# Preparation of a graph network: features in pieces, unrolled first tables, staggered split, relation rows later

## The edit

The features are loaded in four pieces, each with its own semaphore; the row of ones lies in `xaT` itself, so that the first tables are made from `xaT` without a staging copy. Their loop is unrolled and rotates over six PSUM banks, and the middle part of `a3` is made by VectorE instead of ScalarE. The weights of layer 0 and the first indices are loaded on ScalarE's queue, those of the later layers with the late loads. `agg` is zeroed by GpSimd at the start, and `place_i` lies in `b3` instead. `split_rows` is staggered by one group, in all five layers. `last_type` and `rel_sb` are made, and `x_rows` loaded, ahead of the third message layer instead of in the preparation.

```diff
-    LATE = 2 + LAYERS + 4 * RLAYERS
-    LOADED = 16 * 4
-    FIRST_LOADED = 16 * (1 + 3 * LAYERS)
+    PIECES = -(-NG // 2)
+    LATE = 2 + LAYERS + 4 * RLAYERS + 3 * (LAYERS - 1)
+    LOADED = 16 * 2
+    FIRST_LOADED = 16 * 3
...
-        place_i = agg[0:PAIRS, :, :]...
+        place_i = b3[0:PAIRS, :, :, :]...
+        first_ps = [bank[:, :].rearrange("p (w d) -> p w d", d=2 * D)
+                    for bank in (step_ps[0], step_ps[1], pre[0], pre[1], found, sums)]
...
 @block.sync
-            sp.dma_start(xaT[0:D, :], xT).then_inc(first_loaded, 16)
-            for l in range(LAYERS):
-                (w_ij_all of layer l: three loads on first_loaded)
-            (chunk_dst, dst_sb, src_sb, src_last, all on loaded)
+            for k in range(PIECES):
+                part_of = slice(2 * k * GN, min(2 * (k + 1) * GN, NP))
+                sp.dma_start(xaT[0:D, part_of], xT[:, part_of]).then_inc(xT_loaded[k], 16)
+            (chunk_dst on chunk_loaded, src_last on last_loaded, src_sb and dst_sb on loaded)
...
+            for l in range(1, LAYERS):
+                late += [(w_ij_all of layer l: the three loads)]
...
-            for b in range(BUFFERS):
-                load_indices(M, b, b, src)
...
             sp.dma_start(base_dram.rearrange("(p a) -> p a", a=2), window_base[:, :]).then_inc(range_stored, 16)
+            sp.wait_ge(rows_made, 2)
+            sp.dma_start(row_dram.rearrange("(p a) e -> p (a e)", a=2), row_f).then_inc(rows_stored, 16)
             sp.wait_ge(range_stored, 32)
             (loads of range_row and base_bc)
-            sp.wait_ge(rows_made, 2)
-            (store of row_dram)
...
-            sp.wait_ge(rel_rows_made, 1)
-            sp.dma_start(xres[:, :, :], x_rows.rearrange("(w p) d -> p w d", p=P)).then_inc(x_loaded, 16)
 @block.gpsimd
+            pool.memset(agg[:, :, :], 0.0).then_inc(agg_zeroed, 1)
 @block.scalar
-            with act.Fori(0, NG) as j:
-                msg_tables(None, j, j)
-            act.wait_ge(first_loaded, FIRST_LOADED)
+            def first_tables(j):
+                for s, (a, b) in enumerate(HALF):
+                    u = 2 * j + s
+                    act.wait_ge(ab_done, u + 1)
+                    (b_rows, then a3[..., 0:D], from first_ps[u % 6]; no a_mid here)
+                act.wait_ge(b_copied, 2 * j + 4)
+                (store to msg_table[0] on msg_stored)
+            (three loads of w_ij_all, layer 0; four loads of idx; col_ps from col_id)
+            for j in range(NG):
+                first_tables(j)
...
                 act.wait_ge(found_done, NCH * l + 1)
-                with act.Fori(0, NG) as j:
-                    (hi of group j; wait split_rest; mid of group j)
+                act.wait_ge(places_stored, 16)
+                take_hi(0)
+                with act.Fori(0, NG - 1) as j:
+                    take_hi(j + 1)
+                    take_mid(j)
+                take_mid(NG - 1)
...
             set_weights(LAYERS - 1)
+            act.wait_ge(rel_rows_made, 1)
+            act.dma_start(xres[:, :, :], x_rows.rearrange("(w p) d -> p w d", p=P)).then_inc(x_loaded, 16)
 @block.tensor
+            pe.wait_ge(first_loaded, FIRST_LOADED)
+            for j in range(NG):
+                pe.wait_ge(xT_loaded[j // 2], 16)
+                pe.wait_ge(ones_made, 2 + j // 2)
+                for s, (a, b) in enumerate(HALF):
+                    u = 2 * j + s
+                    if u >= len(first_ps):
+                        pe.wait_ge(b_copied, u - len(first_ps) + 3)
+                        pe.wait_ge(a_rested, u - len(first_ps) + 3)
+                    for w in range(a, b):
+                        last = nc.tensor.matmul(first_ps[u % len(first_ps)][:, w - a, :],
+                                                xaT[0:D + 1, (j * GROUP + w) * P:(j * GROUP + w + 1) * P],
+                                                w_ij_all[:, 0, :], start=True, stop=True)
+                    last.then_inc(ab_done, 1)
...
-            with pe.Fori(0, NG) as j:
-                msg_tables(j, w_ij_all[:, 0, :], staged=xT_staged)
 @block.vector
+            nc.vector.memset(w_ij_all[D:D + 1, :, D:], 0.0).then_inc(ones_made, 1)
+            for k in range(PIECES):
+                nc.vector.memset(xaT[D:D + 1, 2 * k * GN:min(2 * (k + 1) * GN, NP)], 1.0).then_inc(ones_made, 1)
...
-            (stage_x and the looped first_tables with the staging copy)
+            def first_tables(j):
+                (wait a_lo; a_rest of both halves from first_ps; copy to the mid part; subtract to the lo part)
+            for j in range(NG):
+                first_tables(j)
-            dve.wait_ge(loaded, LOADED)
+            dve.wait_ge(chunk_loaded, 16)
             (window_range and window_base)
+            dve.wait_ge(last_loaded, 16)
             (src_last and row_f)
+            (place_i, moved here from behind the picks)
+            dve.wait_ge(loaded, LOADED)
             (candidate and picks; dst_rel and the ready rows, as before)
-            dve.wait_ge(late_loaded, 16 * LATE)
-            (last_type and rel_sb)
             for q in range(2):
                 build_mask(q, 1)
-            dve.wait_ge(places_stored, 16)
-            nc.vector.memset(agg[:, :, :], 0.0).then_inc(agg_zeroed, 1)
...
 def split_rows(l):
-                (in a loop: rest of group j, then lo of group j)
+                take_rest(0)
+                with dve.Fori(0, NG - 1) as j:
+                    take_rest(j + 1)
+                    take_lo(j)
+                take_lo(NG - 1)
...
             split_rows(LAYERS - 1)
+            dve.wait_ge(late_loaded, 16 * LATE)
+            (last_type and rel_sb)
             make_rel_weights()
```

More of the change, by code:

```diff
@@ L160, in gnn_kernel @@
         rel_rows = [rel_buffer[:, k, :] for k in range(GROUP)]
-        place_i = agg[0:PAIRS, :, :].rearrange("p w d -> p (w d)")[:, 0:CHUNK].bitcast(I16)
+        place_i = b3[0:PAIRS, :, :, :].rearrange("p k w d -> p (k w d)")[:, 0:2 * CHUNK].bitcast(I16)
         chunk_dst = rel_buffer[0:PAIRS, :, :].rearrange("p k d -> p (k d)")[:, 0:2 * CHUNK].bitcast(I32) \
@@ L216, in gnn_kernel @@
         setup_dve = sem("setup_dve")
+        setup_act = sem("setup_act")
+        ones_made = sem("ones_made")
         rows_made = sem("rows_made")
@@ L255, in gnn_kernel @@
         agg_zeroed = sem("agg_zeroed")
-        xT_staged = sem("xT_staged")
+        xT_loaded = [sem(f"xT_loaded{k}") for k in range(PIECES)]
+        chunk_loaded = sem("chunk_loaded")
+        last_loaded = sem("last_loaded")
         ab_done = sem("ab_done")
@@ L432, in _ @@
         def _(sp):
-            sp.dma_start(xaT[0:D, :], xT).then_inc(first_loaded, 16)
-            for l in range(LAYERS):
[L436 to L439, removed]
+            for k in range(PIECES):
+                part_of = slice(2 * k * GN, min(2 * (k + 1) * GN, NP))
+                sp.dma_start(xaT[0:D, part_of], xT[:, part_of]).then_inc(xT_loaded[k], 16)
+            sp.dma_start(chunk_dst[:, :, :], dst_rows.rearrange("(p a) e -> p a e", a=2)).then_inc(chunk_loaded, 16)
+            sp.dma_start(src_last, src_rows.rearrange("(p a) e -> p (a e)", a=2)).then_inc(last_loaded, 16)
+            sp.dma_start(src_sb[:, :], src).then_inc(loaded, 16)
             sp.dma_start(dst_sb[:, :], dst).then_inc(loaded, 16)
-            sp.dma_start(src_sb[:, :], src).then_inc(loaded, 16)
-            sp.dma_start(src_last, src_rows.rearrange("(p a) e -> p (a e)", a=2)).then_inc(loaded, 16)
             sp.wait_ge(const_pool, 1)
@@ L450, in _ @@
             late += [(b_upd_all[:, l:l + 1], upd_b[l, :].unsqueeze(1)) for l in range(LAYERS)]
+            for l in range(1, LAYERS):
+                late += [(w_ij_all[0:D, l, 0:D], msg_w[l, 0:D, :]),
+                         (w_ij_all[0:D, l, D:], msg_w[l, D:2 * D, :]),
+                         (w_ij_all[D:D + 1, l, 0:D], msg_b[l:l + 1, :])]
             for r, (ba, co, ws, bi) in enumerate([(bases1, coef1, wself1, bias1),
@@ L521, in _ @@
             sp.dma_start(base_bc[:, :], base_dram.unsqueeze(0).to_broadcast([P, NCH])).then_inc(range_loaded, 16)
-            sp.wait_ge(rows_made, 2)
-            sp.dma_start(row_dram.rearrange("(p a) e -> p (a e)", a=2), row_f).then_inc(rows_stored, 16)
             sp.wait_ge(rows_stored, 16)
@@ L664, in root @@
                 act.activation(rstd[:, :], var[:, :], ACT.Sqrt, bias=eps_col[:, :]).then_inc(std_done, 1)
-            with act.Fori(0, NG) as j:
-                msg_tables(None, j, j)
-            act.wait_ge(first_loaded, FIRST_LOADED)
+            def first_tables(j):
+                for s, (a, b) in enumerate(HALF):
+                    u = 2 * j + s
+                    act.wait_ge(ab_done, u + 1)
+                    act.activation(b_rows[:, j * GROUP + a:j * GROUP + b, :], first_ps[u % len(first_ps)][:, 0:b - a, D:],
+                                   ACT.Copy).then_inc(b_copied, 1)
```

(88 more changed lines are left out.)

## The computation

```python
# three times (L = 3)
m_in = concatenate([x[dst], x[src], edge_attr], axis=1)
m = relu(m_in @ msg_w[l] + msg_b[l])
agg = segment_sum(m, dst)
x = relu(concatenate([x, agg], axis=1) @ upd_w[l] + upd_b[l])
# then
x = layernorm(x0 + x)
# twice
W = einsum('rb,bio->rio', coef, bases)           # 8 relations from 4 bases
h = segment_sum(einsum('ni,rio->rno', h, W)[etype, src], dst) + h @ wself + bias
# then
x = layernorm(x + h)
```

## The kernel as it stood

| | |
|---|---|
| median of 3 runs | 8840.75 us (8839.05 to 8842.48) |
| profiled execution's own time | 8841.43 us |
| its span | 8839.6 us |
| PE, PEld, DVE, ACT, POOL busy | 85%, 68%, 74%, 33%, 73% |
| POOL, gathers of `msg_table` | 4104, mean 949 ns |
| POOL, gathers of `rel_table` | 2736, mean 947 ns |
| chain that ended last | POOL 42%, PE 27%, issue 20%, DVE 5% |
| split, one group: ACT L723 and L725, DVE L1308 and L1311 | 562 and 576 ns, 616 and 624 ns |
| `rel_sb` from `src_sb` (DVE L1218) | 1793 ns |

### Profiler output for the unedited kernel

One profiled execution on the slowest core, in us unless ns is written; L12 is line 12 of the kernel. 1 busy time (PEld: TensorE's weight loads), 2 busy tenths in 40 slices (PEclk: granted clock), 3 DMA queues, 4 the chain that ended last, 5 costly groups with the idle time before them and its releaser, 6 DMA issues.

```text
span 8839.6 us, 217409 instructions
## 1 busy us (share of the span) xinstructions
PE 7545.4 (85%) x68964; PEld 6015.6 (68%) x68965; DVE 6518.1 (74%) x9686; ACT 2916.8 (33%) x3763; POOL 6488.6 (73%) x6855
## 2 busy tenths in 40 slices
PE   6888888878888888888888887888888888888887
PEld 5777777767777776666677765666666666666666
DVE  6776777767766777766677767777888778888887
ACT  3444434444443443444444442111111122222222
POOL 5777777767777776777777775777777767777776
PEclk9999999999999999999999998888899888888888
DMA  4333333323333333333333331222222211111111
GB/s 94 74 72 72 73 73 72 73 67 73 72 72 72 72 74 68 70 75 77 76 77 74 79 79 34 43 43 43 39 38 43 43 38 35 35 35 35 35 34 33
DMA packets 716266, 527.72 MB, mean 60 GB/s; under 512 B 315359, under 2 KB 518212, under 8 KB 715942
## 3 DMA queue, kind: packets, MB, share of 16 engines
q0 software_dynamic: 218880, 224.57, 13.8%
q1 hardware_dynamic: 457576, 268.92, 12.4%
q10 hardware_dynamic: 39648, 32.12, 1.1%
HBM read 490.74 MB, written 32.62 MB: 59 GB/s over the span
## 4 chain that ended last, share of the span: by engine, by line
POOL 42%; PE 27%; issue 20%; DVE 5%; DVEq 2%; DMA 2%; ACT 2%; POOLq 0%; ACTq 0%; SPq 0%
POOL gath L566 42%; PE found L811 15%; PE pre L827 3%; PE sums L802 3%; PE pre L794 2%; DVEq L426 1%; PE x_sums L802 1%; PE step_ps L951 1%; DMA gath<-rel_table,idx 1%; PE pre L864 1%; DVE picked L1040 1%; DVE hot L1060 1%; DVE mask L1033 0%; DMA gath<-msg_table,idx 0%; PE step_ps L893 0%
## 5 line engine op out<-in xcount | busy, mean ns | idle before, releaser
L566 POOL DMA_INDIRECT gath<-msg_table,idx x4104 | 3894.9, 949 | 1409.8 <-issue 1305.7
L811 PE MATMUL found<-b,mask 128*128 128x256 bf16 x38220 | 4449.5, 278 | 455.5 <-DVE picked L1040 411.3
L811 PEld LDWEIGHTS found<-b,mask 128*128 128x128 bf16 x38220 | 3789.4, 102 | 1442.7 <-issue 619.4
L566 POOL DMA_INDIRECT gath<-rel_table,idx x2736 | 2590.9, 947 | 919.1 <-issue 896.4
L1033 DVE TENSOR_TENSOR mask<-col_ps,row 128x1664 bf16<-128x1664 f32 x982 | 1849.2, 1883 | 201.9 <-DMA row<-row_dram 201.3
L802 PEld LDWEIGHTS sums<-m,hot 128*128 128x128 f32 x7840 | 998.4, 199 | 300.6 <-issue 189.7
L1060 DVE TENSOR_TENSOR hot<-col_ps,dst_rel 128x1024 fp32r<-128x1024 f32 x980 | 1190.7, 1215 | 12.8 <-PE sums L802 12.3
L802 PE MATMUL sums<-m,hot 128*128 128x128 f32 x7840 | 1112.4, 287 | 62.8 <-issue 37.2
L827 PE MATMUL pre<-w_e_diag,attr 128*128 (+1 forms) x1176 | 713.5, 691 | 421.2 <-issue 404.3
L616 ACT ACTIVATE apart<-places,minus_place 128x1024 bf16<-128x1024 int16 x588 | 675.3, 1148 | 993.9 <-DMA places<-place_dram 834.3
L749 ACT ACTIVATE pre<-gath 128x512 f32 (+1 forms) x392 | 235.8, 602 | 1879.1 <-SPq L485 1002.1
(11 more groups left out here) (135 smaller groups left out, 4621.8 us busy)
## 6 DMA issues: line engine op xcount, KB each, us to landing
places<-place_dram SPq DMA_DIRECT2D x588, 256.0 KB
gath<-msg_table,idx POOLq DMA_INDIRECT x4104
row<-row_dram SPq DMA_DIRECT2D x982, 64.0 KB
gath<-rel_table,idx POOLq DMA_INDIRECT x2736
attr<-in_edge_attr SPq DMA_DIRECT2D x588, 64.0 KB
rel_table<-rel_buffer ACTq DMA_DIRECT2D x98, 256.0 KB
idx<-in_src SPq DMA_DIRECT2D x588, 4.0 KB
idx<-rel_sb SPq DMA_DIRECT2D x392, 4.0 KB
```

Source lines behind the costliest of these rows:

```text
L566: pool.indirect_dma_start(gath[:, b * TILES + u, :], None, table, bass.IndirectOffsetOnAxis(ap=idx[b][:, u:u + 1], axis=0)).then_inc(S["ga ...
L811: last = nc.tensor.matmul(found[:, 0:wins * D], mask[q][:, i, :], b3[:, k, CANDIDATES * i:CANDIDATES * i + wins, :].rearrange("p w d -> p ...
```

## On the chip

The kernel needs nearly the same time, 0.21% less.

The kernel after takes 8821.78 us (median of 13 runs, 8817.74 to 8827.25) against 8840.63 us for the kernel before beside it (8837.88 to 8844.43): a ratio of 0.9979, 95% interval 0.9971 to 0.9987, or 18.9 us less. The profiled execution took 8822.78 us, its span is 8820.9 us.

The account below looks back on a forecast made before the run. GpSimd's gathers, one per 1.25 us and at most 28 ahead, were taken to bound the kernel. Gains of 23 us (gather 29), 3.5 (first relation layer) and 1 (other splits) gave 8840.75 - 27.5, about 8813 us, range 8802 to 8828.

Parts of the forecast that it names:

- The first start: In the preparation: 3.4 us per table group, first matmul at about 8 us, first gather at about 37 instead of 52.8.
- The head start of 28 gathers: GpSimd's first 28 gathers, run ahead of the rest: 41 us instead of 44.6 without the zeroing beside them, ending at 78.
- The second release: In the preparation: TensorE starts at 68, finishes chunk 0 at 77; gather 29 moves from 101.2 to about 78, 23 us.
- The other splits: The four later splits: each 5 us shorter, counting 3.5 us in the first relation layer and 1 for the rest.
- way to the other side: Before the third message layer: relation rows and x_rows delay gathers there, start gains little, 8846 us; slower had chance 0.03.

## Looking back

### Why the prediction was right, and which term it missed

**The main cause** of the 18.9 us is the shorter preparation, as forecast. GpSimd issues 6,840 gathers, nearly all 1.25 us apart, and may run only 28 of them ahead; so both its first gather and the end of its first standstill set the end of the kernel. The first gather moved from 52.8 to 35.1 us and the 29th from 101.2 to 75.6, and the lead of about 25 us is still there when the third message layer starts. That such a shift reaches the end was shown by holding back the loads: the kernel after then had its 29th gather 12.6 us later, ended 11.7 us later in its trace and was only 2.2 us under the kernel before instead of 18.9; the kernel before, held back by 8.4 us, took 7.5 us longer. How the 25.6 us divide among the parts of the new preparation is in part argued: the stagger, the banks and the relation rows were each put back alone, the staging copy, the zeroing on GpSimd and the order of the loads were not.

**The first start.** Forecast were 3.4 us for a group of tables, a first matmul at 8 us and a first gather at 37; measured were 3.0, 9.8 and 35.1. The forecast had the first matmul at 8 us because it needs one piece of the features only. That was not what it waited for: the first piece had landed 4.9 us after its issue at 0.8 us, and the first matmul started when the weights of the first layer were in. The chain of waits, before:

```profile
5.96 7.29 DMA w_ij_all<-in_msg_b
```

and after:

```profile
2.40 7.34 DMA w_ij_all<-in_msg_b
```

Before, the wait was for the last of the loads for all three layers, issued behind the features on SyncE's queue; after, it is for the last load of the first layer alone, issued 3.6 us earlier on ScalarE's. With two PSUM banks instead of six a group took 3.4 us and gather 29 came 0.9 us later, so that the banks were the lesser part, against 5.0 us for a group in the old loop with its staging copy.

**The head start of 28 gathers** was put at 41 us instead of 44.6; it took 39.5. The stretching by VectorE is to be seen in the timelines. Before:

```profile
67.00 1.79 DVE L1218 SCALAR_TENSOR_TENSOR rel_sb<-xres,rel_sb 128x1568 int32<-128x1568 int32 x1
67.09 2.52 POOL L566 DMA_INDIRECT gath<-msg_table,idx  x1 [0.31 <-issue]
...
72.41 4.54 POOL L566 DMA_INDIRECT gath<-msg_table,idx  x1 [0.30 <-issue]
72.99 2.67 DVE L1223 MEMSET agg<- 128x3136 f32 x1 [0.60 <-issue]
```

After, in the same work:

```profile
38.77 2.27 DVE L1224 TENSOR_TENSOR b<-rel_buffer,window_base 98x2048 int16<-98x2048 int32 x1
39.04 3.45 POOL L572 DMA_INDIRECT gath<-msg_table,idx  x1 [0.30 <-issue]
```

A gather lasts 0.94 us, but 2.52, 4.54 or 3.45 us where one of these instructions of VectorE runs beside it (in the last two, further short ones directly behind it). Not every long instruction does this: beside the masks (1.85 us each) and a reduction of 2.27 us gathers kept their 0.94 us. The Trainium skill, SBUF — State Buffer, section "SBUF: two separate sides", says that VectorE and GpSimd share a pair of ports, which an instruction of VectorE in a 2-port mode, or one with two inputs in SBUF against a GpSimd operation that reads SBUF (a gather reads its indices there), holds for its whole length, and that GpSimd cannot write the descriptors of its transfers while VectorE runs in a 2-port mode. The making of `rel_sb` and that of `b` have two inputs in SBUF, and the gathers beside them end only after them (at 69.6 and 42.5 us, the instructions at 68.8 and 41.0); that agrees. The zeroing has no input, and no run here tells this lock from another cause. With the zeroing done by GpSimd before its first gather, and the relation rows gone, two of the long gathers are gone.

**The second release.** Forecast: TensorE at 68, gather 29 at 78, a gain of 23 us. Measured: 64.8, 75.6, a gain of 25.6 us. VectorE's work ahead of its first step of the split was forecast to end near 57 and ended at 54.4, and the split then took the ten microseconds that were forecast, up to 64.8. The prediction put the old split at 15 us; by the lines that it names it took 16.0.

**The other splits.** Forecast: nothing where GpSimd does not stand still, 3.5 us in the first relation layer, 1 us for the rest. In the traces the lead grows from 15.4 to 19.3 us at the start of the first relation layer, 3.9 us, and stays within 1 us in the second and third message layers. With all five splits serial again, the kernel was 15.2 us slower against its kernel before; in its trace 6.7 us of that arise in the preparation and 5.1 in the first relation layer, and 0.2 up to the start of the third message layer. That part of the forecast is confirmed in kind; the split in the preparation was worth more than the 5 us by which it is shorter.

**The term that was missed** is what comes after: the sum carried the preparation's gain to the end undiminished and allowed nothing for the third message layer. That layer took 10 us more (1835.8 instead of 1825.9 us). The preparation and the first relation layer together give 25.6 + 3.9 = 29.5 us, 2 us more than the forecast of 27.5 us; less the 10 us that makes 19.6, against 18.9 measured. So the time lies in the range because the range was wide enough for a loss that the sum did not have: it is 9 us above the 8813 us of the forecast. The prediction's way to the other side did put a loss into the third message layer, by the relation rows and `x_rows` in front of it; but with these back in the preparation the layer still took 6.4 us more than before. The loss comes at the norm and relation steps, where GpSimd stands still until a chunk is done. The chain of waits around one of them, before:

```profile
4632.31 0.59 issue
4632.90 1.10 PE pre L827 x2
...
4644.09 0.64 DVE agg L1293
4644.73 5.71 issue
4650.44 2.07 PE pre L827 x2
```

After:

```profile
4610.83 0.70 issue
4611.53 1.10 PE pre L865 x2
...
4622.71 0.64 DVE agg L1331
4623.35 5.72 issue
4629.07 2.07 PE pre L865 x2
```

Behind another step, before:

```profile
4387.93 0.64 DVE agg L1293
4388.56 5.95 issue
4394.52 2.07 PE pre L827 x2
```

After:

```profile
4363.92 0.64 DVE agg L1331
4364.56 7.01 issue
4371.57 2.07 PE pre L865 x2
```

"issue" is time in which TensorE waits for nothing that the profile shows. The short gap in front of a chunk is 0.70 us there where it was 0.59, and the long one behind a step is in some places as before and in others 1 us longer or more. TensorE's own instructions, counted in the traces from the first matmul of chunk 30 of the layer to that of chunk 195, say how much this makes (us; the gaps are those in front of the first matmul of a chunk, and the last column follows from the mean granted clock):

| kernel | length | busy | 147 gaps under 2 us | 5 gaps of about 6 us and more | time at 1.2 GHz |
|---|---|---|---|---|---|
| before | 1509.9 | 1302.8 | 55.5 | 32.6 | 154 |
| after | 1521.3 | 1308.5 | 59.5 | 35.1 | 164 |
| all four traces of the old code | 1508.6 to 1510.5 | 1302.8 to 1304.7 | 54.9 to 56.2 | 31.3 to 32.6 | 150 to 157 |
| six of the new code | 1517.9 to 1523.3 | 1302.2 to 1308.5 | 58.6 to 59.9 | 35.1 to 39.1 | 157 to 167 |
| the seventh, TensorE's code moved by 209 instructions | 1520.2 | 1310.4 | 62.3 | 30.8 | 171 |

Of the 11.4 us between before and after, 4.0 are short gaps, 2.5 the long ones, and 5.7 are busy time; what is left became 0.8 us shorter. TensorE's granted clock fell to half (1.2 instead of 2.4 GHz) after its idle time at these steps: in the kernel after it was 0.50 from 4601 to 4607 us and 1.00 from 4608 to 4618, and the 39 `found` matmuls of a chunk took 5.89 us in the first stretch and just behind it, 4.02 in the second. It was at half 10 us longer in the kernel after, which by an estimate from these figures costs 5 us and makes up the busy time. But the clock does not part the two codes: two traces of the old code and one of the new have the same 157 us. The short gaps do.

**Why the gaps are longer stays open.** The layer took 1823 to 1828 us in all four traces of the old code and 1832 to 1838 us in all seven of the new. It is hardly chance, since the sums of the short gaps part in the same way, though two of the four old traces are of executions 5 and 8 us below the median of their kernel. It is not one of these alone: not the relation rows and `x_rows` in front of the layer (1832.3 us with them back in the preparation, and the loss begins only behind the first norm step), not the stagger (1838.2 without it), not the six banks (1838.2 with two), not the hour at which the layer starts (1826.3 in the old code held back by 8 us, 1835.6 in the new held back by 13), and not the length of the programs (1823.1 in the old code with four engines' programs as long as the new). Where the code lies is not ruled out: with TensorE's code moved by 209 instructions in the new kernel the long gaps went back to 30.8 us, while the short ones grew to 62.3 and the layer kept its 1837.4 us. The numbers of the semaphores, the order of the loads and the queues that they use, and two of the excluded parts together, were not tried.

### What to carry to other kernels

Where one engine's queue of equal transfers bounds a kernel, look for the few places at which it has used up its lead; work shortened there counted nearly in full here, and the same work shortened where GpSimd had its lead counted next to nothing. Read that lead off at every stage of both traces, not at the end alone: a gain made in the first 100 us can be partly given back thousands of microseconds later. And look in the timeline for instructions of VectorE beside which a GpSimd transfer is stretched, here those with two inputs in SBUF and a zeroing, and keep them away from stretches in which GpSimd has no lead in hand.

### What the runs showed of the hardware

TensorE's short gaps depend on things that its own work does not show. In the kernel before, none of the 588 gaps in front of a chunk of the three message layers lies between 0.77 and 0.80 us. With 47 instructions that do nothing put in ahead, 37 of the 196 gaps of the first layer and 40 of the second did, and none of the third, whose code is another copy; with four engines' programs made longer it was 15 and 18, and again none. In the kernel after 3 of the third layer's did, and with 209 instructions put in 31, and none in the first two layers. The first of these shifts left the total as it was. The last was 15.9 us under its kernel before, the kernel after 18.9 under its own, a difference that these runs do not resolve.

A gather of GpSimd beside VectorE's zeroing of 128x3136 float32, and the first subtraction of the split behind it, took 4.54 us instead of 0.94, 4.54 or 4.55 in all four traces of the old code.
